# Gated rows in a tile of their own, and router products spread between the recurrent ones

### Which function is being tuned?

```python
xn = _layernorm(x)
# recurrent half: s
k = xn @ W_z.T + b_z
log_tilde_h = _g_log(xn @ W_h.T + b_h)
...                                   # a scan in logarithms over time, normed
# mixture of experts, E = 8, one expert a token, F = 512
router_logits = xn @ router_w.T
gate = sigmoid(max(router_logits)); expert = argmax(router_logits)
xs = xn * gate
routed = (silu(xs @ wg[expert]) * (xs @ wu[expert])) @ wd[expert]
shared = (silu(xn @ sg) * (xn @ su)) @ sd
x = x + s * silu(routed + shared)
```

### What was edited?

Three things. The gated rows of tiles 0 to 3 move from `MB` to the last 1028 columns of `y`, that is to the last four columns of `y`'s tile 3 and to tiles 4 to 7. The wait for their four scatters moves from step 1's product to the copy of step 3's result into `y`. And the narrow router products and the recurrent ones change order: before it was recurrent 2 and 3, router tiles 2 and 3, the turning of tiles 6 and 7, router tiles 4 to 7, recurrent 4 and 5; after it recurrent 3 stands ahead of router tiles 4 to 7.

```diff
-        gated_rows = [MB[:, 3072 - (4 - t) * RW:3072 - (3 - t) * RW] for t in range(4)] + ob
+        gated_rows = [yflat[:, NT * D - (4 - t) * RW:NT * D - (3 - t) * RW] for t in range(4)] + ob
...
             def inner_rows(m):
                 dve.wait_ge(sem("s_silu"), m + 1)
-                if m == 1:
-                    dve.wait_ge(sem("s_scat0"), 64)
...
                 if not is_block(m):
+                    if m == 3:
+                        dve.wait_ge(sem("s_scat0"), 64)
                     dst = y[:, tile_of(m), :]
...
             recurrent_inputs(2)
-            recurrent_inputs(3)
             router((2, 3))
             turned(6)
             turned(7)
-            pe.wait_ge(sem("s_xnT1"), 6)
-            router((4, 5))
+            recurrent_inputs(3)
             pe.wait_ge(sem("s_xnT1"), NT)
-            router((6, 7))
+            router((4, 5, 6, 7))
             recurrent_inputs(4)
             recurrent_inputs(5)
```

### What did one profiled run look like?

One profiled execution on the slowest core, in us unless ns is written; L12 is line 12 of the kernel. 1 busy time (PEld: TensorE's weight loads), 2 busy tenths in 40 slices (PEclk: granted clock), 3 DMA queues, 4 the chain that ended last, 5 costly groups with the idle time before them and its releaser, 6 DMA issues.

```text
span 465.4 us, 8153 instructions
## 1 busy us (share of the span) xinstructions
PE 440.0 (95%) x2408; PEld 297.3 (64%) x2408; DVE 313.4 (67%) x1051; ACT 265.3 (57%) x677; POOL 195.6 (42%) x275
## 2 busy tenths in 40 slices
PE   3999998999999999999999999997999999999992
PEld 2766556666766766768777878643665566666652
DVE  6199678776777778788998858574554356225666
ACT  2544627576676667788787753369832176453122
POOL 2068439678787767731111001057301582132210
PEclk9999999999999999999999999989899999999998
DMA  8891270747846110010000007899100111100032
GB/s 263 215 282 38 47 214 12 104 81 86 118 73 82 42 45 1 2 46 2 2 2 1 1 1 272 316 389 355 35 23 13 38 44 45 52 29 24 23 113 92
DMA packets 35786, 42.17 MB, mean 91 GB/s; under 512 B 10176, under 2 KB 29760, under 8 KB 35232
## 3 DMA queue, kind: packets, MB, share of 16 engines
q1 hardware_dynamic: 34496, 38.58, 32.0%
q0 software_dynamic: 1104, 3.02, 1.8%
q10 hardware_dynamic: 144, 0.07, 0.1%
HBM read 27.22 MB, written 6.04 MB: 71 GB/s over the span
## 4 chain that ended last, share of the span: by engine, by line
PE 80%; DVE 8%; issue 3%; DMA 3%; ACT 3%; POOL 3%; SPq 0%; DVEq 0%; ACTq 0%
PE ps L1616 15%; PE ps L1630 9%; PE ps L236 7%; PE ps L1506 6%; PE ps L229 6%; PE ps L1273 6%; PE ps L228 4%; PE ps L1345 4%; PE ps L1396 4%; PE ps L1309 3%; PE ps L1530 3%; PE ps L1286 2%; PE ps L1443 2%; ACT MB L280 2%; PE ps L1303 2%
## 5 line engine op out<-in xcount | busy, mean ns | idle before, releaser
L270 POOL TENSOR_SCALAR MB<-MB,ri 128x128 f32<-128x128 f32 (+1 forms) x128 | 69.7, 557 | 34.3 <-DVE ri L262 33.8
L280 ACT ACTIVATE MB<-MB,mx 128x128 f32<-128x128 f32 (+1 forms) x128 | 57.1, 447 | 45.9 <-DVE mx L247 45.8
L280 ACT ACTIVATE R<-R,mx 128x128 f32<-128x128 f32 (+1 forms) x128 | 50.6, 446 | 12.2 <-DVE mx L247 11.9
L247 DVE CUSTOM_DVE_ANT_0 MB<-ps,tables 128x128 f32<-128x128 f32 (+1 forms) x128 | 40.3, 352 | 23.5 <-PE ps L229 23.3
L1616 PE MATMUL ps<-EXP,rope_feat 128*128 x120 | 54.1, 594 | 0.0
L733 DVE TENSOR_TENSOR MB<-MB,ps 128x512 f32<-128x512 f32 x23 | 15.8, 686 | 53.4 <-ACT MB L1250 25.0
L1250 ACT ACTIVATE MB<-ps 128x512 f32<-128x512 f32 x23 | 13.7, 597 | 61.2 <-PE ps L1616 61.1
L247 DVE CUSTOM_DVE_ANT_0 R<-ps,tables 128x128 f32<-128x128 f32 (+1 forms) x128 | 40.3, 354 | 7.8 <-PE ps L229 7.5
L256 DVE COPY EXP<-ps 128x384 f32<-128x384 f32 x80 | 43.7, 547 | 1.8 <-PE ps L236 1.8
L1616 PEld LDWEIGHTS ps<-EXP,rope_feat 128*128 128x128 f32 x120 | 22.5, 190 | 23.8 <-issue 23.4
L1015 POOL DMA_INDIRECT token_rows<-MB,row_i x15 | 16.6, 1107 | 49.8 <-DVE MB L752 49.2
(11 more groups left out here) (253 smaller groups left out, 1022.7 us busy)
## 6 DMA issues: line engine op xcount, KB each, us to landing
EXP<-in_w_gu SPq DMA_DIRECT2D x8, 1024.0 KB, 13.3
R<-R SPq DMA_DIRECT2D x64, 64.0 KB, 2.0
EXP<-in_w_dn SPq DMA_DIRECT2D x8, 512.0 KB, 13.0
EXP<-in_w_nope SPq DMA_DIRECT2D x1, 2048.0 KB, 11.4
EXP<-in_w_o SPq DMA_DIRECT2D x1, 2048.0 KB, 12.6
EXP<-xn SPq DMA_DIRECT2D x16, 128.0 KB, 4.6
EXP<-EXP SPq DMA_DIRECT2D x16, 128.0 KB, 4.9
MB<-sorted_rows SPq DMA_DIRECT2D x15, 128.5 KB, 2.0
```

The costliest lines, as they stand in the source:

```text
L247: last = nc.vector.tensor_tensor_reduce(out=c.scr[l % c.scr_depth][:, lo:hi], in0=ps[:, c.banks[u % c.depth], lo:hi], in1=mask[:, lo:hi], ...
L270: last = nc.gpsimd.tensor_scalar(v[:, lo:hi], v[:, lo:hi], ri[:, at, k + q:k + q + 1], 1.0, ALU.mult, ALU.mult)
L280: last = nc.scalar.activation(c.prob[l % c.prob_depth][:, lo:hi], c.scr[l % c.scr_depth][:, lo:hi], ACT.Exp, bias=c.least(l, q), scale=-1. ...
```

### How fast was the old version?

| what | value |
|---|---|
| median of three runs | 469.4 us |
| the profiled execution: time, span | 467.56 us, 465.4 us |
| TensorE (PE) busy | 440.0 us, 95% |
| VectorE (DVE), ScalarE (ACT), GpSimd (POOL) busy | 67%, 57%, 42% |
| chain that ended last: TensorE's share | 80% |
| granted clock, 300 to 305 us, share of full speed | 0.69 |
| a load of 128 sorted rows (`MB<-sorted_rows`), issue to landing, median | 2.0 us |

### Did it help?

The kernel now needs 0.61% less time.

The kernel takes 466.63 us (median of 8 runs, 464.74 to 468.38) against 469.14 us before (8 runs, 468.19 to 470.74): ratio 0.9939, 95% interval 0.9919 to 0.9959, that is 2.5 us faster.

What follows compares the result with a forecast made beforehand. TensorE was taken to bound the stretch: 2.78 + 1.72 + 1.81, together 6.3 us at most, capped at about 3.9 by the expert rows' load. With 0.5 us for the clock: 469.4 - 3.9 + 0.5 = 466.0 us, range 463.7 to 469.3.

Steps and rivals of the forecast that it cites:

- The direction: Whole kernel: faster by over 0.5% with chance 0.67, within 0.5% 0.27, slower 0.06.
- the wait that the new place removes: Tile 1's product waiting for the scatter: TensorE's 2.78 us stand goes, plus 1.72 us of slow down product behind it.
- the cap on the gain: At the first expert rows, loaded only after all eight scatters: about 3.9 us can be gained before TensorE stops there.
- the price of the new wait: At the first expert rows: a clock falling in the new wait takes back part of the gain, counted with 0.5 us.
- the 6.3 us that the prediction added up: TensorE's stretch from 296 us: removed stand 2.78, slow down product 1.72, slow recurrent products 1.81 us; together 6.3 at most.
- the new stand: TensorE before the first expert rows: a wait of some 2 us moved to a new place.
- almost all TensorE's own work: Chain of waits from 296 us on: TensorE bounds it, with two losses.
- VectorE's rank chain: Ahead of the scatters, which hang on it: it moves by perhaps 0.3 us.
- The order of the products: Recurrent products behind the narrow ones: splitting the narrow products probably keeps the clock up, 5.25 - 3.44 = 1.81 us.
- The step that would have made it slower: Four router tiles in one piece drop the clock for the third and fourth recurrent product: scatters 1.8 us later.
- The other half of that way: The new wait drops the clock for a down and half a gate product, 3.4 us; both halves give about 471 us.

### Why was the prediction right, and what was mis-sized?

The kernel became 2.5 us faster (466.63 us against 469.14, ratio 0.9939, interval 0.9919 to 0.9959); forecast were 3.4 us. The direction, the wait that the new place removes and the cap on the gain held; what holds the cap in place was only half seen, and the price of the new wait was too low.

**Main cause.** The gated rows no longer lie over the buffers of the shared expert's step 1, so VectorE's product of that step no longer waits for four scatters to land, and TensorE no longer stands still 2.78 us in front of step 1's transposes. The new place alone, with the old order of products, gives 466.26 us against 468.71 us beside it, ratio 0.9951 (interval 0.9932 to 0.9969), which is the whole gain within the intervals.

**The cap: right, to 0.1 us.** The prediction said that about 3.9 us could be gained before TensorE stops at the first expert rows, whose load can't come earlier. The load starts 35.57 us behind the first recurrent product both before and after the change. TensorE gets past the wait at 37.65 us instead of 41.53 us (331.43 - 293.78, and 332.57 + 0.44 - 291.48, since the rows' transposes came behind four others of 0.44 us): 3.88 us. In the profiled executions it arrives in front of that wait 3.88 + 2.62 = 6.50 us earlier, so about the 6.3 us that the prediction added up did come, and 2.62 us of them went into the new stand (it said some 2 us). That the cap fits to 0.1 us is in part luck, since the load stayed where it was for reasons other than the one given.

**Why the load doesn't move: only half right.** The prediction read the chain of waits before the change as almost all TensorE's own work. It was not: from 307.25 to 324.86 us it ran through VectorE's ranking, GpSimd's issues and the landing of the fourth scatter, 17.6 us. The prediction hung the load on the scatters and these on VectorE's rank chain, with 0.3 us to come. The rank chain did move (the cast that writes the row numbers started 312.69 - 293.78 = 18.91 us behind the first recurrent product instead of 311.14 - 291.48 = 19.66), by 0.75 us, and the load did not. Two things hold it, one behind the other. The experts' weight loads keep the DMA engines full until about 32.7 us and the scatters land behind them: with one expert's 1.5 MB left out the load started at 34.64 us instead of 35.57. Then the issue of the scatters binds: with VectorE's large add also held back until the eighth was issued, the load started at 33.43 us and TensorE did not wait for it. The add held back alone, with all weight loads, changed the load by 0.01 us.

**The clock: the mis-sized term.** The prediction counted 0.5 us for a clock that falls in the new wait. It cost 1.7 us: the down product behind the stand takes 2.82 us instead of 1.73 and the gate and up products 4.03 instead of 3.43. The prediction had this price in its own rows: behind the old stand of 2.78 us the down product had taken 1.72 us too long. Another 0.22 us is no clock: the two transposes right behind the wait take 0.44 us instead of 0.22, in the kernel with the stand filled as well, whose clock stayed at 1.00. So in the profiled executions 3.88 - 1.09 - 0.60 - 0.22 = 1.97 us are left between the first recurrent product and the first cumulative product (47.33 us instead of 49.29); the medians show 2.5 us, and the difference was not followed. That the stand is what lowers the clock was shown by filling it: with three unused products of 2.6 us in all put in front of the rows, the same two pieces of work took 1.73 and 3.43 us and the kernel 464.24 us, ratio 0.9899, though the load came no earlier. The old stand had cost the clock in the same way (3.45 us for the down product behind it), so the change takes one stand with slow work behind it away and makes another of nearly the same length. What it gains is that step 1's transposes, a down product, a pair of gate and up products and the transposes of step 2 now run in front of the stand and no longer behind it.

**The order of the products: a gain that has no place to go.** The prediction named 5.25 - 3.44 = 1.81 us for the recurrent products behind the narrow ones, inside a sum that the load caps, and the cap is right. Two things were not foreseen. The new order alone, with the gated rows in their old place, gains only 0.7 us (468.02 us, ratio 0.9982, interval 0.9965 to 0.9998); TensorE then stands longer for step 1's product, 3.35 us instead of 2.78. And the slow recurrent products of the profile before are no fixed cost: with the place changed and the old order kept, the same eight products ran at full clock in the profiled execution (3.68 us on the timeline against 5.38). How often they are slow in the old order was not measured, so what the order is worth stays open.

**The step that would have made it slower** (the clock falling behind four router tiles in one piece) did not come: in all six profiles with the new order the eight recurrent products behind them took 3.68 us on the timeline, their time at full clock. The other half of that way, a slow down product and gate product behind the new wait, did come, with 1.7 us of the 3.4 us named.

### What carries over to other kernels?

When a buffer is given its own space, look up what the next wait behind the freed one is, on the same chain, and count its start time in the profile before: the gain ends there, here at a load whose time did not move by 0.01 us. Price a stand of TensorE with the slow work behind it too (here 1.7 us on top of 2.62), and compare it with moving independent work into it. A clock fall seen in one profiled execution is a sample; before it is written into a sum, it has to be seen in a second one.

### What did the runs show of the hardware that was not expected?

- GpSimd's issue of an indirect scatter takes 0.96 us undisturbed and is held up by a VectorE add of two 128x2048 float32 inputs in SBUF (2.29 us): 2.13 us, or 2.69 us with only the place changed, when it began within the add, each time ending about 0.83 us behind the add's end, and 0.96 us when the add was held back. The add is not the only one: after the change the third scatter's issue, beside two VectorE operations of one 128x2056 input each, took 2.11 us. The Trainium skill, page "SBUF — State Buffer", section "Who interferes with whom", says that such an add, with both inputs in SBUF, contends with GpSimd's reads, and infers that the generation of DMA descriptors is not hindered by it. The first half agrees with these rows. The inference does not carry over to an indirect scatter, whose issue as a whole was held up; whether that is the generation of its descriptors or the reading of its row numbers no run here tells apart.
- Where the DMA engines are full, an earlier issue need not land a scatter earlier. With all weight loads in flight, full until about 32.7 us, the load behind the scatters began at 35.55 to 35.77 us whether the issues ended at 31.80 or at 32.98 us. It followed the issues, by 1.63 to 1.67 us, where they ended later (34.24 us, load at 35.87) or one weight load was left out (32.97 and 31.80 us, load at 34.64 and 33.43).
- TensorE's clock moved between its two levels, 2.4 and 1.2 GHz, behind a stand: the granted clock was 0.74 of full speed in the five microseconds around and behind the stand of 2.62 us, and 1.00 from 325 to 340 us with the stand filled.
